# A third buffer for the gathered key/value rows, in the space of x

### What is the reference?

```python
kw = _typed_rel(k[src], rel_att, etype)
a = (kw * q[dst]).sum(-1) * rel_pri.T[etype] / jnp.sqrt(jnp.float32(D))
m = _typed_rel(v[src], rel_msg, etype)
amax = jax.ops.segment_max(a, dst, num_segments=N)
ex = jnp.exp(a - amax[dst])
den = jax.ops.segment_sum(ex, dst, num_segments=N)
attn = ex / jnp.maximum(den[dst], 1e-09)
h = jax.ops.segment_sum(m * attn[:, :, None], dst, num_segments=N).reshape(N, DIM)
h = _typed_linear(h, Wa, ntype)
h = h * gate + x * (1.0 - gate)
y = x + h      # then layernorm; x is read again here
```

### What does the change do?

The gathered rows get three buffers instead of two, and so do their indices and semaphores. The third buffer lies in the first 32 tiles of xr. When the last block in it has been weighed, these 32 tiles of x are loaded a second time, and the node stage waits for that load. ScalarE prepares indices two blocks ahead instead of one.

```diff
@@ -132,7 +132,8 @@
         assert NP_ + NBUF * ABUF <= at
         abuf = [arena[:, NP_ + k * ABUF:NP_ + (k + 1) * ABUF].rearrange("p (n f) -> p n f", n=KB) for k in range(NBUF)]
         big = part["big"]
-        kv = big.rearrange("p (a t f) -> p a t f", a=2, t=TPB)
+        kv = [big[:, a * TPB * 2 * D:(a + 1) * TPB * 2 * D].rearrange("p (t f) -> p t f", t=TPB) for a in range(2)]
+        kv.append(xr[:, 0:2 * TPB, :].rearrange("p n f -> p (n f)").rearrange("p (t f) -> p t f", t=TPB))
         relb = part["relb"].bitcast(BF16).rearrange("p (a n) -> p a n", a=2)
         negs = part["negs"].rearrange("p (a k e) -> p a k e", a=2, k=2)
         qwin = part["qwin"].rearrange("p (t f) -> p t f", t=TPB)
@@ -151,7 +152,7 @@
         xm, xT = xmT[:, 0, :, :, :], xmT[:, 1, :, :, :]
         vw = xmT[:, :, :, :, :].rearrange("p k a t f -> p (k a t) f")
         qkv = part["qkv"].rearrange("p (a k f) -> p a k f", a=2, k=3)
-        idxr = sb("idxr", [P, 2, TPB], I32)
+        idxr = sb("idxr", [P, 3, TPB], I32)
         logit, mxf, mxb, dif, exT = (part["square"][:, k * P:(k + 1) * P] for k in range(5))
         nti = part["square"][0:NT, 0:P].bitcast(I32)
         ntf = part["square"][0:NT, P:2 * P]
@@ -239,7 +240,7 @@
         tabs_complete = sem("tabs_complete")
         idx_ready = sem("idx_ready")
         gathers_begun = sem("gathers_begun")
-        kv_land = [[sem(f"kv_land{a}_{g}") for g in range(NG)] for a in range(2)]
+        kv_land = [[sem(f"kv_land{a}_{g}") for g in range(NG)] for a in range(3)]
         rel_in = [sem(f"rel_in{a}") for a in range(2)]
         neg_in = [sem(f"neg_in{a}") for a in range(2)]
         act_link = sem("act_link")
@@ -402,6 +403,10 @@
             each_step(0, NB, feed)
 
 
+            sp.wait_ge(vw_ready, NG * (max(b for b in range(NB) if b % 3 == 2) + 1))
+            sp.dma_start(xr[:, 0:2 * TPB, :], x[0:2 * TPB * P, :].rearrange("(i p) f -> p i f", p=P)).then_inc(x_in, 16)
+
+
             def a_block(l, b):
 
                 B, c = NBLK * l + b, DCH[b // (NT // KB)]
@@ -476,7 +481,7 @@
                 G.indirect_dma_start(a_tab, bass.IndirectOffsetOnAxis(cell[:, t:t + 1], 0), tot[:, t:t + 1], None)\
                  .then_inc(cells_saved, 16)
 
-            def gather(b, i, par, peeled):
+            def gather(b):
                 pool.wait_ge(idx_ready, b + 1)
                 pool.sem_inc(gathers_begun, 1)
                 if b == SB:
@@ -485,18 +490,18 @@
                     pool.wait_ge(tot_ready, 1)
                     pool.wait_ge(cell_ready, 1)
                 for g in range(NG):
-                    if not peeled:
-                        if b >= SB:
-                            scatter(NG * (b - SB) + g)
-                        pool.wait_ge(vw_ready, NG * (b - 2) + g + 1)
+                    if b >= SB:
+                        scatter(NG * (b - SB) + g)
+                    if b >= 3:
+                        pool.wait_ge(vw_ready, NG * (b - 3) + g + 1)
                         pool.sem_inc(gathers_begun, 1)
                     for s in range(GRP):
                         t = g * GRP + s
-                        G.indirect_dma_start(kv[:, par, t, :], None, kv_tab,
-                                             bass.IndirectOffsetOnAxis(idxr[:, par, t:t + 1], 0))\
-                         .then_inc(kv_land[par][g], 16)
+                        G.indirect_dma_start(kv[b % 3][:, t, :], None, kv_tab,
+                                             bass.IndirectOffsetOnAxis(idxr[:, b % 3, t:t + 1], 0))\
+                         .then_inc(kv_land[b % 3][g], 16)
             for b in range(NB):
-                gather(b, b // 2, b % 2, b < 2)
+                gather(b)
             for t in range(NG * (NB - SB), T1):
                 scatter(t)
 
@@ -575,11 +580,11 @@
             copy_tab(NT - 1, (NT - 1) // 2, (NT - 1) % 2)
 
 
-            def indices(b, par, peeled, n_land):
-                if not peeled:
+            def indices(b):
+                if b >= 3:
                     for g in range(NG):
-                        act.wait_ge(kv_land[par][g], n_land)
-                S.activation(idxr[:, par, :], idx_c[:, bass.ds(b * TPB, TPB)], ACT.Copy).then_inc(idx_ready, 1)
+                        act.wait_ge(kv_land[b % 3][g], 64 * (b // 3))
+                S.activation(idxr[:, b % 3, :], idx_c[:, bass.ds(b * TPB, TPB)], ACT.Copy).then_inc(idx_ready, 1)
 
             def one_hot_T(b, i, par, g):
 
@@ -622,7 +627,9 @@
             act.wait_ge(edge_cols, EG)
             act.wait_ge(exw_zero, 1)
             act.wait_ge(zero_set, 2)
-            indices(0, 0, True, 0)
+            indices(0)
+            indices(1)
+            indices(2)
 
             def attend(b, i, par, peeled):
                 al.at((TPB + NG) * (b - 1) + NG + 2)
@@ -630,8 +637,8 @@
                     act.dma_start(a_flat[z, :, :].rearrange("p (a f) -> p a f", a=2),
                                   zero.rearrange("p (a f) -> p a f", a=1).to_broadcast([P, 2, KB * 256]))\
                        .then_inc(a_rest_zeroed, 16)
-                if not (b == NB - 1):
-                    indices(b + 1, 1 - par, False, 64 * (i + par))
+                if b + 2 < NB:
+                    indices(b + 2)
                 one_hot_T(b, i, par, 2)
                 one_hot_T(b, i, par, 3)
                 for g in range(NG):
@@ -640,7 +647,6 @@
                 if not (b == NB - 1):
                     one_hot_T(b + 1, i + par, 1 - par, 0)
                     one_hot_T(b + 1, i + par, 1 - par, 1)
-            indices(1, 1, True, 0)
             al.at(0)
             for g in range(NG):
                 one_hot_T(0, 0, 0, g)
@@ -680,9 +686,9 @@
             root(2, NT)
             normalize(2)
 
-            for a in range(2):
+            for a in range(3):
                 for g in range(NG):
-                    act.wait_ge(kv_land[a][g], 64 * (NB // 2))
+                    act.wait_ge(kv_land[a][g], 64 * len(range(a, NB, 3)))
             S.activation(src_i[:, T1:ET], src_c[:, T1:ET], ACT.Copy).then_inc(src_ready, 1)
             for c, (c0, cw) in enumerate(CH):
                 act.wait_ge(x1_turned, c + 1)
@@ -1180,9 +1186,9 @@
 
             def products(b, i, par, g):
 
-                dve.wait_ge(kv_land[par][g], 64 * (i + 1))
+                dve.wait_ge(kv_land[b % 3][g], 64 * (b // 3 + 1))
                 dve.wait_ge(q_done, NG * b + g + 1)
-                kg = kv[:, par, g * GRP:(g + 1) * GRP, 0:D]
+                kg = kv[b % 3][:, g * GRP:(g + 1) * GRP, 0:D]
                 dl.inc(V.tensor_tensor(kg, kg, bank[g % 2][:, :].rearrange("p (s f) -> p s f", s=GRP), ALU.mult))
 
             def logits(b, par, g):
@@ -1191,7 +1197,7 @@
                 if g == 0 and not (b == 0):
                     dve.wait_ge(logit_turned, b)
                 V.tensor_reduce(logit[:, g * GRP * H:(g + 1) * GRP * H].rearrange("p (s h) -> p s h", h=H),
-                                kv[:, par, g * GRP:(g + 1) * GRP, 0:D].rearrange("p s (h d) -> p s h d", d=DH),
+                                kv[b % 3][:, g * GRP:(g + 1) * GRP, 0:D].rearrange("p s (h d) -> p s h d", d=DH),
                                 AX.X, ALU.add).then_inc(logit_done, 1)
 
             def flags(c, i, pc):
@@ -1263,7 +1269,7 @@
                 if not (c == 0):
                     dve.wait_ge(agg_done, NG * (c - 1) + g + 1)
                 V.tensor_tensor(vw[:, g * GRP:(g + 1) * GRP, :].rearrange("p s (h d) -> p s h d", d=DH),
-                                kv[:, pc, g * GRP:(g + 1) * GRP, D:2 * D].rearrange("p s (h d) -> p s h d", d=DH), exw[:, g * GRP:(g + 1) * GRP, 0:H].rearrange("p s (h a) -> p s h a", a=1)
+                                kv[c % 3][:, g * GRP:(g + 1) * GRP, D:2 * D].rearrange("p s (h d) -> p s h d", d=DH), exw[:, g * GRP:(g + 1) * GRP, 0:H].rearrange("p s (h a) -> p s h a", a=1)
                                 .to_broadcast([P, GRP, H, DH]), ALU.mult).then_inc(vw_ready, 1)
 
             def scale_open(c, firsts):
@@ -1384,6 +1390,7 @@
                     dve.wait_ge(acc_added, ET)
                 V.tensor_tensor(acc[:, c0:c0 + cw], acc[:, c0:c0 + cw], bank[1 + c % 3][:, 0:cw], ALU.mult).then_inc(attn_scaled, 1)
 
+            dve.wait_ge(x_in, 48)
             V.tensor_tensor(yr, xr[:, :, :], keep[:, :].rearrange("p (n a) -> p n a", a=1).to_broadcast([P, NT, D]),
                             ALU.mult).then_inc(y_set, 1)
             dve.wait_ge(y_set, 1)
```

### Where does the old version spend its time?

How to read it: one execution, slowest core, us unless ns; L and a number is a source line. 1 busy time by engine, 2 the same in 40 slices (tenths; PEclk the granted TensorE clock), 3 DMA queues, 4 the chain that set the end, 5 groups by cost and what they waited for, 6 DMA issues and landing times. The chain is left out here.

```text
span 5432.9 us, 56346 instructions
## 1 busy us (share of the span) xinstructions
PE 3751.9 (69%) x16302; PEld 2551.6 (47%) x16302; DVE 2340.9 (43%) x7762; ACT 911.0 (17%) x2048; POOL 2621.9 (48%) x2767
## 2 busy tenths in 40 slices
PE   3788556555545555555014899996999996999994
PEld 2677455554444444444012545553545544545552
DVE  2333255554445444454018354334454335453335
ACT  0111244433333333333002100000000000000001
POOL 0000244444544545445750366665566664666663
PEclk7899766666666666666557999998999997999996
DMA  7777466653333333333001577775777774777772
GB/s 257 295 310 306 163 221 221 219 164 90 97 100 90 104 90 97 99 91 99 2 1 55 213 277 272 266 286 191 269 270 272 272 277 169 286 276 272 271 269 76
DMA packets 366630, 1039.07 MB, mean 191 GB/s; under 512 B 77908, under 2 KB 250249, under 8 KB 323571
## 3 DMA queue, kind: packets, MB, share of 16 engines
q1 hardware_dynamic: 250050, 658.42, 33.1%
q0 software_dynamic: 108112, 321.99, 17.8%
q10 hardware_dynamic: 8160, 55.05, 2.6%
HBM read 806.54 MB, written 228.66 MB: 191 GB/s over the span
## 5 line engine op out<-in xcount | busy, mean ns | idle before, releaser
L518 POOL DMA_INDIRECT stage<-h_tab,earr x1536 | 1453.4, 946 | 1008.6 <-issue 428.5
L991 PE MATMUL bank<-arena,xr 128*128 128x512 f32 (+1 forms) x3822 | 1725.9, 595 | 46.6 <-issue 33.1
L495 POOL DMA_INDIRECT arena<-kv_tab,idxr x832 | 806.3, 969 | 1041.4 <-DVE arena L1265 737.2
L991 PEld LDWEIGHTS bank<-arena,xr 128*128 128x128 f32 x3822 | 702.8, 192 | 793.2 <-issue 782.6
L1496 DVE TENSOR_TENSOR sums<-sums,bank 128x128 f32 x1536 | 433.3, 282 | 967.2 <-remote 592.9
L1467 DVE TENSOR_SCALAR oh<-iota_j,earr 128x128 f32<-128x128 f32 x1536 | 557.8, 370 | 91.2 <-issue 26.5
L849 PE MATMUL bank<-oh,arena 128*128 128x128 f32 x1664 | 349.9, 340 | 332.4 <-issue 331.3
L963 PEld LDWEIGHTS bank<-oh,stage 128*128 128x128 f32 x3072 | 414.6, 199 | 329.7 <-issue 305.5
L963 PE MATMUL bank<-oh,stage 128*128 128x128 f32 x3072 | 440.6, 286 | 129.9 <-issue 107.4
L832 PE MATMUL bank<-arena 128*128 128x128 f32 x1664 | 330.5, 355 | 279.3 <-issue 230.3
L846 PE MATMUL bank<-oh,stage 128*128 128x128 f32 x1664 | 316.0, 345 | 220.8 <-issue 202.8
(11 more groups left out here) (212 smaller groups left out, 3241.3 us busy)
## 6 DMA issues: line engine op xcount, KB each, us to landing
arena<-a_tab SPq DMA_DIRECT2D x273, 1792.0 KB
a_tab<-sums POOLq DMA_DIRECT2D x61, 1792.0 KB, 9.1
a_tab<-arena ACTq DMA_DIRECT2D x30, 1792.0 KB
arena<-q_tab SPq DMA_DIRECT2D x832, 64.0 KB
kv_tab<-stage SPq DMA_DIRECT2D x48, 768.0 KB, 4.6
arena<-rel_d SPq DMA_DIRECT2D x52, 512.0 KB
stage<-h_tab,earr POOLq DMA_INDIRECT x1536
arena<-kv_tab,idxr POOLq DMA_INDIRECT x832
```

The source lines that it names most:

```text
L495: G.indirect_dma_start(kv[:, par, t, :], None, kv_tab, bass.IndirectOffsetOnAxis(idxr[:, par, t:t + 1], 0))\
L518: G.indirect_dma_start(gring[:, (q % NG) * GRP + s, :], None, h_tab[l], bass.IndirectOffsetOnAxis(src_i[:, t:t + 1], 0)).then_inc(row_land ...
L991: mm = M.matmul(o_[:, 0:cw], xr[:, n, :], abuf[B % NBUF][:, n % KB, 0:cw], start=n == 0, stop=n == NT - 1)
```

### How long did it take before?

| what | us |
| --- | --- |
| median of three runs | 5436.76 |
| lowest, highest | 5432.1, 5439.29 |
| the profiled execution, its own time | 5434.63 |
| its span | 5432.9 |
| first gather of attention (line 495) begins | 621.34 |
| last gather of attention begins | 2580.92 |
| busy in the span: PE, DVE, ACT, POOL | 3751.9, 2340.9, 911.0, 2621.9 |
| gathers of line 495: busy, idle before them | 806.3, 1041.4 |
| of that idle time, ended by DVE's line 1265 | 737.2 |

### What was expected?

Attention was taken as bound by GpSimd's burst plus the chain behind it, 24.0 + 4.3 + 11.4 us per block, unchanged by the third buffer. The ends, 11.4 + 4.3 us saved against 20 to 22 lost, gave +5 us: 5442 us, range 5375 to 5462.

### What happened to the run time?

About level: a run takes 0.18% more time than it did.

| | before | after |
| --- | --- | --- |
| median of 22 runs each | 5436.3 us | 5447.62 us |
| ratio, with its 95% interval | | 1.0018 (1.0012 to 1.0025) |
| the profiled execution, its own time | 5434.63 us | 5440.63 us |
| its span | 5432.9 us | 5438.9 us |
| first gather of attention | 621.34 us | 616.49 us |

The kernel became 11.3 us slower, and the period of a block did not move. The diff puts the wait for the second load of x ahead of line 1394 (1387 before): that line, and not line 1456, which writes into xr, is the first to read x behind attention.

A forecast was written before the change was run, and what follows sets the result against it.

The forecast's parts named there:

- the block's period: In attention, 24.0 us of issues, 4.3 us to VectorE's copy and 11.4 us to the weighing; predicted to stay.
- the stall: In attention, other engines hardly advance while GpSimd issues transfers back to back; VectorE idle 19.72 us before its copy.
- The wait for rows: In attention, the products' wait for landed rows, removed by the third buffer; inside the stall, so worth nothing.
- GpSimd drains whatever buffers it has: In attention, GpSimd runs one block further ahead, until no buffer is free; the next still comes free only at a weighing.
- The ends: Attention's start and end: one wait fewer, 11.4 + 4.3 us less, against one more block left; sum +5 us.
- The unstalled block: Behind GpSimd's long run of scatters, one more block: 20 to 22 us, chain 11.4 us plus about 10 us.
- The second load of x: At attention's end, loading 32 tiles of x again should hide behind the last block.
- The rival, lateness of rows or indices: In attention, late rows or indices cause the stall: up to 600 us saved, about 4850 us; faster by over 0.2%: 0.28.

### Why was the prediction right?

- **The main cause: the block's period is GpSimd's burst of issues plus a chain that gets through only when the burst has ended, and a third buffer shortens neither.** The prediction read 24.0 us of issuing, 4.3 us to VectorE's copy of the chain matmul and 11.4 us of chain to the weighing that frees a buffer, and said that the sum would stay. The period was 39.89 us before and 39.92 us after. So nothing was won in the blocks, and the kernel went from 5436.3 to 5447.62 us mainly by its two ends (13.7 us won at the start, 24.1 lost behind the last gathers, 1.7 lost in between). Three things show that the burst is a term of the period. Where it has 16 issues instead of 20, in the blocks ahead of the scatters, the period was 34.34 us before, 5.55 less for four issues fewer. With half the gathers left out it was 30.2 us, with three buffers and with two. And with GpSimd waiting for landing after every group of four gathers, the copy's idle time fell from 882.9 to 1.7 us and the kernel took 207 us less than the kernel before. So it is long unbroken issuing, and not the number of transfers, that goes with the stall; what it takes from the other engines is open.
- **The wait for rows was worth nothing.** The prediction put it inside the stall. Idle time ahead of the products fell by 50.4 us, and that ahead of the copy behind them grew by 58.6 us.
- **GpSimd drains whatever buffers it has.** The prediction said that one more buffer moves it one block ahead once and then leaves it waiting for the same weighing. Its idle time ahead of a burst is 14.5 us after and 14.6 us before.
- **The ends: right in kind, too small in size.** The prediction booked 15.7 us saved at the start and 20 to 22 us lost at the end, +5 us; the traces have 13.7 us and 24.1 us, and +1.7 us in between, 12.0 us, and the medians differ by 11.3. The net is the difference of two terms of some 20 us, so errors of 2 to 4 us in them doubled it. The saving was booked from the start of the last issue to the next burst, but the next issue would have come 1.3 us later anyway; GpSimd's idle time there was 14.3 us. The end is the term that was mis-sized most: behind the last scatter two blocks need 55.1 us where one needed 31.7, 23.5 us more, of which only 18.0 lie between the two last weighings. The unstalled block itself was thus cheaper than the 20 to 22 us estimated; the other 5.5 us, as I read it, are the block that the run of scatters caught half done and that had more left to do. With the scatters held back by one weighing, and all three buffers, the time was that of before (ratio 1.0000, 0.9991 to 1.0009).
- **The second load of x** was predicted to hide. It was issued 51 us ahead of its reader, and with two buffers and that load alone the ratio was 0.9998 (0.9989 to 1.0007).
- **The rival, lateness of rows or indices,** would have given up to 600 us. The idle time that ended with the arrival of rows was 57.6 us before in all, and most of it was gone after, without a gain.

### What carries over to other kernels?

A deeper buffer pays only if its filler can use the slack while the consumer runs; where the filler's own issuing keeps the consumer from running, it adds no overlap. So before adding buffers, look at what all engines do at the moment an unexplained wait ends: if several restart together just behind the last issue of a burst, shorten or break the burst; here a wait for landing after every four gathers was worth 207 us, and with it the third buffer was worth 10.7 us in one run each. And when the period stays, a schedule shifted by one block still changes the ends: count the blocks that are left behind the last long run of work.

### What was not expected of the hardware?

While GpSimd issued indirect transfers in a long unbroken row, TensorE, VectorE, ScalarE and SyncE slowed down or stood still together. In the run of left-over scatters after block 51 TensorE did one matmul each 2.80 us, in the kernel after:

```profile
2754.72 0.37 PE L838 MATMUL bank<-arena 128*128 128x128 f32 x1 [2.43 <-issue]
2757.52 0.37 PE L838 MATMUL bank<-arena 128*128 128x128 f32 x1 [2.43 <-issue]
2760.32 0.37 PE L838 MATMUL bank<-arena 128*128 128x128 f32 x1 [2.43 <-issue]
```

It was not the traffic: in a stretch of that run (2620 to 2680 us) 0.03 MB moved and the scatters' queue took 1.9% of the 16 engines.

```profile
2672.13 0.17 DVE L1233 TENSOR_TENSOR tmp<-bank,tsel 128x16 f32<-128x16 f32 x1 [69.78 <-issue]
2700.13 0.14 DVE L1248 COPY sx<-sx 8x1 f32<-8x1 f32 x1 [24.74 <-issue]
```

Nor was it one kind of instruction: VectorE sat 69.78 us before a multiplication and 24.74 us before a copy in the same run. Even SyncE's operations on registers (FUSED_REGOPS in the trace; the timelines leave them out) slowed down: in blocks 17 to 51 of the kernel before they took 0.04 us (median) outside the bursts and in their first 10 us, and 0.68 us later in a burst.

The Trainium skill, "SBUF — State Buffer", section "Who interferes with whom", says that of the engines' ports into SBUF only the pair that VectorE shares with GpSimd causes contention, as an exclusive lock. That pair can't be what was short here: TensorE and ScalarE, which by that page have ports of their own, were held as well, and so were the operations on registers. The Trainium skill, "Perfetto Trace Analysis", section "DMA Instruction — SWDGE (GPSIMD)", says that the end which the profile shows of such an instruction is the end of writing descriptors, not of moving data. The trace agrees: of the last issue of the burst before, at 1424.50, 0.99 us are shown, and its last packet began at 1426.71. The others restart about 2 us later still, at 1428.7 to 1428.84; what goes on in between no run here tells.

What is short of the engines stays open. VectorE fell idle 8.6 us into the burst before and 11.0 us into the one after, and a pause of 2 to 3 us after each four or five issues was enough to avoid it in the blocks. But in the graph convolutions TensorE kept its pace through a burst of 16 gathers, 0.39 us for each of 78 matmuls:

```profile
3041.98 30.05 PE L997 MATMUL bank<-arena,xr 128*128 128x448 f32 x78
```

Those gathers went from 3043.25 to 3063.0 us. So length alone does not explain it, and what attention adds, small loads by SyncE at computed addresses or shorter instructions, was not tried.

One rival touches all of this. Every run here lists a span and a granted clock, so each was recorded while it ran, and in the run of left-over scatters some of the records of semaphores are missing: the one that the multiplication at 2672.13 waited for has none between 2531.33 and 2826.07. No run without recording shows whether the stall is there, or as long, when nothing is recorded. The comparison of the two kernels stands, since both were timed in the same way; what the stall costs a kernel that nobody records is open.
